# Attention with both heads' shares transposed in 32x32 blocks and moved by DMA; constants loaded in the order of use; GpSimd writes the normalised rows

## The chip, the cores and the metric

The program runs on one core of one Trainium2 chip. The metric is the device time of one execution in microseconds. The engines are TensorE (PE, whose weight loads stand apart as PEld), VectorE (DVE), ScalarE (ACT), GpSimd (POOL) and SyncE (SP), which here only issues DMAs.

## What is computed

The reference is a chain of two layers over 16 sequences of 512 tokens, 128 channels wide, each sub-layer on normalised rows and added to the stream x:

```
x1 = x  + mamba(layernorm(x))                 # state space scan, 256 inner channels, 16 states
x2 = x1 + experts8(layernorm(x1))             # best of 8 experts
xn = rms_norm(layernorm(x2)); q, k, v = xn @ w_qkv     # 16 heads of 64
x3 = x2 + concat_h(softmax(q_h k_h^T / 8) v_h) @ w_out
x4 = x3 + experts48(layernorm(x3))            # 48 experts, each takes its top tokens
```

The kernel computes this in three stages, one after the other: the scan with the first experts, the attention, and the choice and the run of the 48 experts. The change touches the beginning of the first stage and the whole of the second.

## The kernel before

**The attention, `attention` (L883).** All 16 sequences are written out in a row, each with 8 pairs of heads and 4 tiles of 128 queries for each pair: 32 units for a sequence, 512 in all. The unit is g, its pair j = g // 4. For each unit:

- TensorE makes the scores of both heads, 128 queries by 512 keys each (`score`, L1406), into one of two buffers of `s_ps`. It may do so once the exponentials of the unit two before are out of that buffer (`exped`).
- VectorE takes the largest of each row (`maxes`, L1240), ScalarE makes the exponentials of head 0 and head 1 with their sums (`exps`, L1113), VectorE inverts the sums (`invert`, L1245).
- The shares `probs` are divided by their sums (`even`): head 1 always by GpSimd (L1073), head 0 by GpSimd in even units (L1076) and by ScalarE in odd ones (L1120).
- The shares must be turned so that the keys lie on the partitions. Head 0 goes through TensorE (`turn`, L1415, four transposes into `pt_ps`) and ScalarE, which copies the result to `probs_t` (`turn_half`, L1126). Head 1 goes through VectorE, which transposes blocks of 32x32 into `blocks` (`block_turn`, L1252), and once the four units of a pair are done, 16 DMAs of 64 KB from SP put the blocks in their places in `moved_t` (`move`, L1031), a double buffer.
- TensorE multiplies both with v (`weigh`, L1429), LAG = 8 units later.

The projections q, k, v of the next pair and the work on the whole sequence share one PSUM bank, `m_ps`. VectorE copies q, k and v out of it (L1227, L1231, L1236), so they go one after the other: q at g % 4 == 3, k at 0, v at 1. The sequence before is finished during the present one: `out_project` (L1438, 64 matmuls in the trace for each sequence) at g = AT_PROJECT = 10, for which VectorE's `residual` (L1258) waits; then the statistics of the rows, GpSimd's root (L1063), VectorE's `row_norm` (L1270), `row_turn`, `logits` and the sort keys of the logits. `norm_step` k = 0 to 4 prepares the next sequence, step 4 being the normalised rows `xn` on VectorE (L1220).

Every engine has one instruction stream in program order, so a wait holds up all that is behind it. SP's stream is: for each pair, wait for `blocked` (all four units turned) and for `summed` (the `moved_t` buffer free), issue 16 DMAs; once in a sequence also the two stores of `store`, of which VectorE's `logit_copy` waits for the first (`x3_stored`).

**The beginning, `mamba_and_experts`.** SP issues the load of the first sequence and 20 loads of constants, all on one semaphore `loaded`; ScalarE, VectorE and TensorE wait for all 21. Then the first sequence is normalised (GpSimd), projected, convolved and gated, and its steps `delta` and inputs `du` made by ScalarE and GpSimd, before VectorE's first scan (L688).

Of the kernel before, what the change touches and what calls it, by code (L numbers as in the profile page):

```python
# [18 lines left out]
P = 128  # L19
# [7 lines left out]
TAPS = 4  # L27
# [44 lines left out]
def mamba_and_experts(nc, c, cst, x_all, decay_home, hc_home, NB):  # L72
# [7 lines left out]
    with ExitStack() as ctx:  # L80
# [6 lines left out]
        def sem(name):  # L87
# [29 lines left out]

        stats = sb("stats", [P, TPB, 6], F32)
# [59 lines left out]
        loaded = sem("loaded")  # L178
        x_loaded = sem("x_loaded")
# [23 lines left out]
        soft_done = sem("soft_done")  # L203
        ser_done = sem("ser_done")
# [34 lines left out]
        NLOAD = 20  # L239
        loads = [(w_in[:, :, :], cst["w_in"]), (w_out[:, :, :], cst["w_out"]), (w_xp[:, :, :], cst["w_xp"]),  # L240
                 (w_dt[:, :, :], cst["w_dt"]), (conv_w[:, :, :], cst["conv_w"]), (conv_b[:, :], cst["conv_b"]),
                 (dt_b[:, :], cst["dt_b"]), (skip[:, :], cst["skip"]), (a_log[:, :, :], cst["a_log"]),
                 (pick_b[:, :, :], cst["pick_b"]), (pick_e[:, :, :], cst["pick_e"]),
                 (ident_b[:, :], cst["ident_b"]), (ident_f[:, :], cst["ident_f"]), (w_gate[:, :], cst["w_gate"]),
                 (b_gate[:, :], cst["b_gate"].partition_broadcast(P)), (w1[:, :, :], cst["w1"]),
                 (b1[:, :], cst["b1"]), (w2[:, :, :], cst["w2"]), (b2[:, :], cst["b2"]),
                 (rank8[:, :], cst["rank8"])]
        assert len(loads) == NLOAD
# [16 lines left out]
        def _(sp):  # L265
            sp.dma_start(x_all[:, 0:TPB, :], x_dram[:, 0:TPB, :]).then_inc(loaded, 16)
            for dst, src in loads:
                sp.dma_start(dst, src).then_inc(loaded, 16)
# [26 lines left out]
        def _(pool):  # L295
# [5 lines left out]
            pool.wait_ge(prepared, 6)  # L301
# [12 lines left out]
            def half_series(s):  # L314

                pool.wait_ge(soft_done, 5 * s + 4)
                pool.tensor_tensor(ser[:, :, :], ser[:, :, :], ex[:, :, :], ALU.mult).then_inc(ser_done, 1)

            def deltas(s, par):
                pool.wait_ge(lp_done, s + 1)  # L320
                pool.wait_ge(soft_done, 5 * s + 2)
# [65 lines left out]
            normalise(0)  # L387
            half_series(0)
            deltas(0, 0)
            dus(0, 0)  # L390
# [13 lines left out]
        def _(act):  # L404
            act.wait_ge(loaded, 16 * (NLOAD + 1))
            act.activation(a_exp[:, :, :], a_log[:, :, :], ACT.Exp).then_inc(prepared, 1)
            act.wait_ge(prepared, 6)
# [52 lines left out]
            def soft_exp(s):  # L460
# [3 lines left out]
                act.activation(dt_raw[:, :, :], dt_v[:, :, :], ACT.Relu).then_inc(soft_done, 1)  # L464
                act.wait_ge(soft_done, 5 * s + 1)
                act.activation(ex[:, :, :], ex[:, :, :], ACT.Exp, scale=-1.0).then_inc(soft_done, 1)

            def soft_half(s):
                act.wait_ge(soft_done, 5 * s + 3)
# [3 lines left out]
            def soft_ln(s):  # L473
                act.wait_ge(soft_done, 5 * s + 3)
# [45 lines left out]
            def sequence(i, par, prep, post, tail):  # L520
                for n in range(NST):
# [26 lines left out]
                    if prep:  # L548
# [4 lines left out]
                        if n == 9:  # L553
                            soft_exp(i + 1)
                            soft_half(i + 1)
                    if post:
                        mix_copy(i - 1) if n == 3 else None
                        choice_copies(i - 1) if n == 7 else None

            norm_flip(0)  # L560
# [6 lines left out]
            proj_copy(0, 0)  # L567
            dt_copy(0)
# [3 lines left out]
            soft_ln(0)  # L572
            for n in range(3):
                decays(0, n, 0)
# [15 lines left out]
        def _(dve):  # L590
            dve.wait_ge(loaded, 16 * (NLOAD + 1))
            dve.wait_ge(prepared, 6)
            dve.tensor_scalar(a_neg[:, :, :], a_exp[:, :, :], -1.0, None, ALU.mult).then_inc(v_const, 1)
            dve.tensor_copy(scal[:, 0:8], conv_w[:, :, :].rearrange("p a b -> p (a b)")).then_inc(v_const, 1)
            dve.tensor_copy(scal[:, 8:10], conv_b[:, :]).then_inc(v_const, 1)
            dve.tensor_copy(scal[:, 10:12], dt_b[:, :]).then_inc(v_const, 1)
# [1559 lines left out]
```

## Time and profile before

| | us |
|---|---|
| median of 3 runs (lowest, highest) | 3572.11 (3563.35, 3572.82) |
| the profiled execution | 3567.54 |
| its span in the trace | 3565.7 |
| PE busy over the span | 3057.8 (86%) |
| DVE, ACT, POOL busy | 2648.7 (74%), 2320.6 (65%), 2364.4 (66%) |
| first attention scores to last GpSimd share | 1204 to 3012 |

The profiled execution is 1.8 us longer than its span. The page cuts the span into 40 slices of 89 us and gives the busy share of each engine in tenths; the attention is slices 14 to 34. A group row gives the line, engine, operation, what is written and read, how often, the busy time and mean length, and the idle time of that engine before it with who ended it.

### The profile page before, as it was taken

What the parts mean: (1) busy time and instruction counts of PE and PEld (TensorE: products, weight loads), DVE (VectorE), ACT (ScalarE), POOL (GpSimd) and SP (SyncE); (2) the same over time, 40 slices, a digit from 0 to 9 for tenths busy, and PEclk for the clock granted to TensorE, in tenths of its full rate; (3) what the DMA queues carried; (4) which work ended last, traced back from release to release, by engine and by line L of the source; (5) the groups of instructions that cost most, each with busy time, mean ns of one, the idle gap of its engine ahead of it and who ended that gap; (6) DMA issues with size and microseconds to landing.
All of it is one profiled execution on the core that took longest, in us unless ns stands there. A gap on an engine that the chain in (4) does not pass through costs nothing. (4 is left out here: it accounts for less than half of the span.)

```text
span 3565.7 us, 65520 instructions
## 1 busy us (share of the span) xinstructions
PE 3057.8 (86%) x23361; PEld 2072.5 (58%) x23361; DVE 2648.7 (74%) x4195; ACT 2320.6 (65%) x4485; POOL 2364.4 (66%) x1534
## 2 busy tenths in 40 slices
PE   3788888888887799999999999999999998547775
PEld 1344444444443577777777777777777776435543
DVE  4999999999997477777777777777777775786541
ACT  5788888888884476666666676666666675015543
POOL 3778778777775376667766676666766675007776
PEclk9999999999999899999999999999999999888887
DMA  3100100100100133333333333333333333104443
GB/s 123 41 30 24 37 34 24 36 30 30 36 31 7 43 83 79 80 80 81 79 81 80 78 82 80 81 80 75 85 80 79 79 83 78 39 6 80 89 93 67
DMA packets 173749, 222.90 MB, mean 63 GB/s; under 512 B 50336, under 2 KB 88992, under 8 KB 173344
## 3 DMA queue, kind: packets, MB, share of 16 engines
q1 hardware_dynamic: 155040, 204.28, 21.7%
q0 software_dynamic: 18432, 14.95, 2.9%
q8 instruction: 170, 2.79, 0.4%
q14 instruction: 107, 0.88, 0.1%
HBM read 68.34 MB, written 16.52 MB: 24 GB/s over the span
## 5 line engine op out<-in xcount | busy, mean ns | idle before, releaser
L1073 POOL TENSOR_SCALAR b_probs<-b_probs,b_inv 128x512 f32<-128x512 f32 x512 | 801.9, 1566 | 578.7 <-DVE b_inv L1245 578.7
L1113 ACT ACTIVATE b_probs<-b_s_ps,b_neg_max 128x512 f32<-128x512 f32 x1024 | 695.3, 694 | 456.2 <-DVE b_neg_max L1240 456.2
L341 POOL TENSOR_TENSOR choice_place<-a_h,a_c_row 128x1024 f32<-128x1024 f32 x256 | 545.6, 2134 | 233.7 <-DVE a_h L688 228.5
L1240 DVE TENSOR_REDUCE b_neg_max<-b_s_ps 128x2 f32<-128x1024 f32 x512 | 601.6, 1216 | 46.5 <-PE b_s_ps L1406 46.5
L688 DVE TENSOR_TENSOR_SCAN a_h<-key_home,a_drive 128x1024 f32<-128x1024 f32 x256 | 584.5, 2283 | 25.3
L783 PE MATMUL a_y_ps<-choice_place,a_ident_f 128*128 128x512 f32 x1024 | 509.6, 621 | 107.8 <-POOL choice_place L341 95.7
L1406 PE MATMUL b_s_ps<-b_k_t,b_q_t 64*128 64x256 f32 x4096 | 514.3, 390 | 2.7 <-ACT b_probs L1113 2.7
L1429 PEld LDWEIGHTS b_o_ps<-b_probs_t,b_v 128*64 128x64 f32 x4096 | 444.3, 138 | 121.3 <-issue 104.4
L1429 PE MATMUL b_o_ps<-b_probs_t,b_v 128*64 128x128 f32 x4096 | 505.8, 277 | 7.3 <-DMA b_moved_t<-b_blocks 6.0
L1429 PE MATMUL b_o_ps<-b_moved_t,b_v 128*64 128x128 f32 x4096 | 505.8, 277 | 0.0
L1406 PEld LDWEIGHTS b_s_ps<-b_k_t,b_q_t 64*128 64x128 f32 x4096 | 375.8, 187 | 151.2 <-ACT b_probs L1113 65.7
L1429 PEld LDWEIGHTS b_o_ps<-b_moved_t,b_v 128*64 128x64 f32 x4096 | 444.3, 138 | 0.0
L1126 ACT ACTIVATE b_probs_t<-b_pt_ps 128x512 f32<-128x512 f32 x512 | 306.3, 598 | 151.3 <-PE b_pt_ps L1415 151.3
L1076 POOL TENSOR_SCALAR b_probs<-b_probs,b_inv 128x512 f32<-128x512 f32 x256 | 400.4, 1564 | 0.0
L1415 PE MATMUL b_pt_ps<-attention_ident,b_probs 128*128 128x128 f32 x2048 | 335.1, 286 | 42.3 <-POOL b_probs L1076 38.7
L1252 DVE STREAM_TRANSPOSE b_blocks<-b_probs 128x512 f32<-128x512 f32 x512 | 356.0, 696 | 2.3 <-POOL b_probs L1073 2.3
L783 PEld LDWEIGHTS a_y_ps<-choice_place,a_ident_f 128*128 128x128 f32 x1024 | 183.3, 192 | 299.9 <-POOL choice_place L341 148.0
L681 DVE TENSOR_TENSOR a_drive<-a_du,a_b_ps 128x1024 f32<-128x1024 f32 x256 | 314.2, 1227 | 45.7 <-PE a_b_ps L776 18.4
L1415 PEld LDWEIGHTS b_pt_ps<-attention_ident,b_probs 128*128 128x128 f32 x2048 | 214.6, 141 | 179.6 <-POOL b_probs L1076 93.8
L1245 DVE RECIPROCAL b_inv<-b_sums 128x2 f32<-128x2 f32 x512 | 80.2, 159 | 240.1 <-ACT b_probs L1113 240.1
L482 ACT ACTIVATE key_home<-a_delta,a_a_neg 128x512 f32<-128x512 bf16 x256 | 183.2, 716 | 70.0 <-DVE a_h L688 62.4
L1113 ACT ACTIVATION_READ_ACCUMULATOR b_probs<-b_s_ps,b_neg_max 128x1 f32 x1024 | 215.4, 210 | 0.0
(230 smaller groups left out, 5144.2 us busy)
## 6 DMA issues: line engine op xcount, KB each, us to landing
b_moved_t<-b_blocks SPq DMA_DIRECT2D x2048, 64.0 KB, 2.0
a_c_row<-a_c_rows SPq DMA_DIRECT2D x64, 512.0 KB, 3.6
c_w<-in_e_w SPq DMA_DIRECT2D x48, 256.0 KB, 2.6
out<-x_all SPq DMA_DIRECT2D x16, 256.0 KB, 2.6
token_rows<-b_xl SPq DMA_DIRECT2D x16, 256.0 KB, 3.1
c_w<-in_e_w SPq DMA_DIRECT2D x48, 64.0 KB, 2.6
token_rows<-x_all SPq DMA_DIRECT2D x1, 1536.0 KB, 12.5
c_xg<-token_rows,c_slot_token POOLq DMA_INDIRECT x96, 2.7
```

What stands on the lines that cost most here:

```text
L341: pool.tensor_tensor(hc[:, n % 2, :, :], h[:, n % 4, :, :], c_row[:, n, :].unsqueeze(1).to_broadcast([P, 2, SEQ]), ALU.mult).then_inc(hc_m ...
L681: dve.tensor_tensor(drive[:, :, :], du[:, par, :, :], b_ps[:, :].unsqueeze(1).to_broadcast([P, 2, SEQ]), ALU.mult).then_inc(drove, 1)
L688: dve.tensor_tensor_scan(h[:, n % 4, :, :].rearrange("p a b -> p (a b)"), decay[:, n % 4, :, :].rearrange("p a b -> p (a b)"), drive[:, :, ...
L783: ins = pe.matmul(y_ps[:, k, :], ident_f[:, :], hc[:, n % 2, k, :], start=n == 0, stop=n == NST - 1)
L1073: pool.tensor_scalar(probs[:, g % 4, 1, :], probs[:, g % 4, 1, :], inv[:, g % 4, 1:2], None, ALU.mult).then_inc(evened_second, 1)
L1076: pool.tensor_scalar(probs[:, g % 4, 0, :], probs[:, g % 4, 0, :], inv[:, g % 4, 0:1], None, ALU.mult).then_inc(evened_first, 1)
L1113: ins = act.activation(probs[:, g % 4, h, :], s_ps[:, g % 2, h, :], ACT.Exp, bias=neg_max[:, g % 2, h:h + 1], accum_out=sums[:, g % 2, h:h ...
L1240: dve.tensor_reduce(neg_max[:, g % 2, :], s_ps[:, g % 2, :, :], AX.X, ALU.max, negate=True).then_inc(maxed, 1)
L1252: dve.transpose(blocks[:, n % 2, :, g % 4, :, :].rearrange("p k t q -> p t k q"), probs[:, g % 4, 1, :].rearrange("p (t k c) -> p t k c", ...
L1406: ins = pe.matmul(s_ps[:, g % 2, h, cols], q_t[own_rows, j % 2, t * P:(t + 1) * P], k_t[own_rows, j % 2, cols], start=half == 0, stop=half ...
L1415: ins = pe.transpose(pt_ps[:, g % 2, kt, :], probs[:, g % 4, 0, kt * P:(kt + 1) * P], ident[:, :])
L1429: ins = pe.matmul(o_ps[h * DH:(h + 1) * DH, t * P:(t + 1) * P], v[:, j % V_RING, kt, h * DH:(h + 1) * DH], shares, start=kt == 0, stop=kt ...
```

## The change

**Both heads are turned alike.** `block_turn` transposes head 1 and then head 0, `blocks` and `moved_t` get a head dimension, and each of the 16 DMAs of a pair moves 32 rows of 4 KB where it moved 32 of 2 KB. `turn`, `turn_half`, `probs_t` and the PSUM of `pt_ps` go. GpSimd divides head 0 in three units of four (ScalarE in the fourth). The freed PSUM gives `o_ps` a second buffer and q and v a bank of their own, `qv_ps`; k and the rest keep `m_ps`. q, k and v are copied out by ScalarE. TensorE's stream goes by steps of two units: scores, products with v, projections.

**GpSimd writes the normalised rows** `xn` (`normalise`) and `xl` (`row_norm`) in VectorE's place. The work on the sequence before comes two units later (AT_PROJECT 12, AT_ROW_FLIP 16, AT_LOGITS 20); SP's stores come after the moves of pair 3 where they came after pair 2.

**The beginning.** The constants come in three groups with semaphores of their own, so that each engine waits only for what it needs; VectorE makes the first normalised rows, the first series, delta and du; the tables of ScalarE for sigmoid and exp are loaded ahead by a dummy activation; the Relu comes after the exponential in all sequences.

```diff
@@ attention
-        probs_t = sb("probs_t", [P, T_RING, TPB, P])
-        blocks = sb("blocks", [P, 2, TPB, TPB, TPB, BLOCK])
-        moved_t = sb("moved_t", [P, 2, TPB, TPB, TPB, BLOCK])
+        blocks = sb("blocks", [P, 2, TPB, 2, TPB, TPB, BLOCK])
+        moved_t = sb("moved_t", [P, 2, TPB, 2, TPB, TPB, BLOCK])
...
-        pt_ps = pb("pt_ps", [P, 2, TPB, P])
-        o_ps = pb("o_ps", [P, SEQ])
+        o_ps = pb("o_ps", [P, 2, SEQ])
+        qv_ps = pb("qv_ps", [P, SEQ])
...
+            def normalise(n):
+                pool.wait_ge(scale_made, n + 1)
+                pool.wait_ge(flipped, n) if n else None
+                for t in range(TPB):
+                    ins = pool.tensor_scalar(xn[:, t, :], tiles(n)[:, t, :], moments[:, t, 0:1],
+                                             xscale[:, t:t + 1], ALU.subtract, ALU.mult)
...
-                if g % 2 == 0:
+                if g % 4 != 1:
                     pool.tensor_scalar(probs[:, g % 4, 0, :], probs[:, g % 4, 0, :], inv[:, g % 4, 0:1], None,
                                        ALU.mult).then_inc(evened_first, 1)
...
@@ block_turn (VectorE)
+                for h in (1, 0):
+                    if h == 1:
+                        dve.wait_ge(evened_second, i * NU + g + 1)
+                    elif g % 4 == 1:
+                        dve.wait_ge(evened_act, n + 1)
+                    else:
+                        dve.wait_ge(evened_first, 3 * n + 1 + max(g % 4 - 1, 0))
+                    ins = dve.transpose(blocks[:, n % 2, :, h, g % 4, :, :].rearrange("p k t q -> p t k q"),
+                                        probs[:, g % 4, h, :].rearrange("p (t k c) -> p t k c", t=TPB, c=BLOCK))
+                ins.then_inc(blocked, 1)
...
@@ beginning
-            dve.wait_ge(loaded, 16 * (NLOAD + 1))
+            dve.wait_ge(x_first, 16)
             sums(0)
+            constants_made()
+            first_norm()
             silu(0)
+            first_series()
             log_part(0)
+            first_delta()
```

**The order of VectorE's instructions** where `residual` takes its place, in the second sequence. Before (`b_q_t`, `b_k_t`, `b_v` are the copies of the projections; `x2` after a row counts instructions):

```order
L1240 TENSOR_REDUCE b_neg_max<-b_s_ps 128x2 x2
L1252 STREAM_TRANSPOSE b_blocks<-b_probs 128x4x4x32
L1258 TENSOR_TENSOR x_all<-x_all,b_m_ps 128x512
L1245 RECIPROCAL b_inv<-b_sums 128x2 x2
L1252 STREAM_TRANSPOSE b_blocks<-b_probs 128x4x4x32
L1227 TENSOR_SCALAR b_q_t<-b_m_ps 128x512
L1186 BN_STATS b_stats<-x_all 128x6 x4
L1193 BN_AGGR b_moments<-b_stats 128x2 x4
L1240 TENSOR_REDUCE b_neg_max<-b_s_ps 128x2 x2
```

and with the change:

```order
L1312 TENSOR_REDUCE b_neg_max<-b_s_ps 128x2 x2
L1330 STREAM_TRANSPOSE b_blocks<-b_probs 128x4x4x32 x2
L1317 RECIPROCAL b_inv<-b_sums 128x2
L1336 TENSOR_TENSOR x_all<-x_all,b_m_ps 128x512
L1330 STREAM_TRANSPOSE b_blocks<-b_probs 128x4x4x32 x2
L1317 RECIPROCAL b_inv<-b_sums 128x2
L1278 BN_STATS b_stats<-x_all 128x6 x4
L1285 BN_AGGR b_moments<-b_stats 128x2 x4
L1312 TENSOR_REDUCE b_neg_max<-b_s_ps 128x2 x2
```

Each unit now has two transposes, no copy of a projection stands between them, and one of the two reciprocals of a step lies behind the residual.

**TensorE** at the same place, with the change (`x16` is the product of two units with v, `x32` the output projection; in the rows before, four transposes of `b_probs` stood ahead of each projection and one unit's products were rows of their own):

```order
L1448 MATMUL b_s_ps<-b_k_t,b_q_t 128x256 x8
L1462 MATMUL b_o_ps<-b_moved_t,b_v 64x128 x16
L1434 MATMUL b_qv_ps<-attention_w_v,b_xn_t 128x128 x4
L1471 MATMUL b_m_ps<-attention_w_o,b_o_t 128x128 x32
L1448 MATMUL b_s_ps<-b_k_t,b_q_t 128x256 x8
L1462 MATMUL b_o_ps<-b_moved_t,b_v 64x128 x16
L1423 MATMUL b_qv_ps<-b_xn_t,attention_w_q 128x512
L1428 MATMUL b_m_ps<-b_xn_t,attention_w_k 128x512
```

The output projection stands between the scores of one step and those of the next, behind v.

**GpSimd** in the second sequence, with the change (`L1137` is head 1, `L1140` head 0):

```order
L1137 TENSOR_SCALAR b_probs<-b_probs,b_inv 128x512 x2
L1140 TENSOR_SCALAR b_probs<-b_probs,b_inv 128x512
L1137 TENSOR_SCALAR b_probs<-b_probs,b_inv 128x512
L1140 TENSOR_SCALAR b_probs<-b_probs,b_inv 128x512
L1103 TENSOR_TENSOR b_var_eps<-b_moments,b_eps_t 128x4
L1105 TENSOR_TENSOR b_rstd<-b_var_eps,b_m_half 128x4
L1129 TENSOR_SCALAR b_xl<-x_all,b_moments,b_rstd 128x128 x4
L1137 TENSOR_SCALAR b_probs<-b_probs,b_inv 128x512
```

Seven divisions for four units stand where six stood, and the four rows of `b_xl` follow the root.

## Rows read from the trace of the kernel before

**Rows 1.** The page: the span, and the 40 slices of PE and its granted clock
```profile
span 3565.7 us, 65520 instructions
...
PE   3788888888887799999999999999999998547775
...
PEclk9999999999999899999999999999999999888887
```

**Rows 2.** Busy time in a stretch (columns PE, PEld, DVE, ACT, POOL, clock, DMA share, GB/s)
```profile
1800.00:2256.50 456.50, 443.62 (x4305) 342.51 (x4302) 336.00 (x642) 304.09 (x745) 312.92 (x214) 1.00 0.33 80
```

**Rows 3.** One line's instructions from 1700 us on: first and last start
```profile
L1108 ACT ACTIVATE b_xn_t<-b_m_ps,b_gain x5: 706/708/708, 1752.8 to 2207.6; 128x512 f32<-128x512 f32 x5
```

**Rows 4.** Groups of that stretch (busy us, mean ns of one, idle before)
```profile
L1073 POOL TENSOR_SCALAR b_probs<-b_probs,b_inv 128x512 f32<-128x512 f32 x129 | 202.0, 1566 | 143.0 <-DVE b_inv L1245 143.0
L1240 DVE TENSOR_REDUCE b_neg_max<-b_s_ps 128x2 f32<-128x1024 f32 x129 | 151.6, 1216 | 11.7 <-PE b_s_ps L1406 11.7
L1252 DVE STREAM_TRANSPOSE b_blocks<-b_probs 128x512 f32<-128x512 f32 x128 | 89.0, 696 | 0.0
L1415 PE MATMUL b_pt_ps<-attention_ident,b_probs 128*128 128x128 f32 x513 | 84.2, 286 | 9.5 <-POOL b_probs L1076 8.6
L1126 ACT ACTIVATE b_probs_t<-b_pt_ps 128x512 f32<-128x512 f32 x128 | 76.5, 598 | 38.1 <-PE b_pt_ps L1415 38.1
...
L1438 PE MATMUL b_m_ps<-attention_w_o,b_o_t 128*128 128x128 f32 x256 | 29.2, 275 | 0.0
L1227 DVE TENSOR_SCALAR b_q_t<-b_m_ps 128x512 f32<-128x512 f32 x32 | 21.3, 667 | 12.7 <-PE b_m_ps L1381 12.7
...
L1270 DVE TENSOR_SCALAR b_xl<-x_all,b_moments,b_rstd 128x128 f32<-128x128 f32 x16 | 5.0, 456 | 0.0
```

**Rows 5.** Instructions in order of time: scores, maxima, first turn, exponentials
```profile
2001.69 2.00 PE L1406 MATMUL b_s_ps<-b_k_t,b_q_t 64*128 64x256 f32 x16
...
2002.87 2.35 DVE L1240 TENSOR_REDUCE b_neg_max<-b_s_ps 128x2 f32<-128x1024 f32 x2 [0.38 <-PE b_s_ps L1406]
2003.61 0.42 PEld L1415 LDWEIGHTS b_pt_ps<-attention_ident,b_probs 128*128 128x128 f32 x4 [0.33 <-issue]
...
2006.10 0.17 DVE L1245 RECIPROCAL b_inv<-b_sums 128x2 f32<-128x2 f32 x1 [0.25 <-ACT b_probs L1113]
...
2006.46 1.56 POOL L1073 TENSOR_SCALAR b_probs<-b_probs,b_inv 128x512 f32<-128x512 f32 x1 [2.04 <-DVE b_inv L1245]
```

**Rows 6.** SP's issues in order of time, start and length: first and last of one pair
```profile
2081.53 0.51 SPq L1031 DMA_DIRECT2D b_moved_t<-b_blocks  x1
...
2091.95 0.59 SPq L1031 DMA_DIRECT2D b_moved_t<-b_blocks  x1
```

**Rows 7.** DMA issues (KB each, median us from issue to landing), and four issues of 512 KB
```profile
b_moved_t<-b_blocks SPq DMA_DIRECT2D x2048, 64.0 KB, 2.0
...
39.96 1.76 SPq L283 DMA_DIRECT2D a_c_row<-a_c_rows  x4
```

**Rows 8.** VectorE's residual: length, and its engine's idle time before it
```profile
L1258 DVE TENSOR_TENSOR x_all<-x_all,b_m_ps x16: 686/687/687, 1354.9 to 3041.0; 128x512 f32<-128x512 f32 x16
...
  PE b_m_ps L1438: 112.2, 16
```

**Rows 9.** The beginning in order of time
```profile
17.75 0.87 DVE L607 BATCH_NORM_STATS2 a_stats<-x_all 128x6 f32<-128x128 f32 x4
22.91 0.58 PE L735 MATMUL a_wide<-a_ident_b,a_xn 128*128 128x128 bf16 x4 [22.91 <-POOL a_xn L312]
33.37 1.28 ACT L437 ACT_TABLE_LOAD   x1
42.68 1.04 ACT L464 ACTIVATE a_dt_raw<-a_dt_v 128x1024 bf16<-128x1024 bf16 x1
50.95 2.11 POOL L323 TENSOR_TENSOR a_delta<-a_dt_raw,a_lp 128x1024 bf16<-128x1024 bf16 x1 [1.36 <-DVE a_lp L625]
56.63 2.29 DVE L688 TENSOR_TENSOR_SCAN a_h<-key_home,a_drive 128x1024 f32<-128x1024 f32 x1
```

More of the change, by code:

```diff
@@ L1158, in sequence @@
                             o_copy(i - 1, NPAIR + j)
[L1159 to L1162 removed]
+                    else:
+                        j = g // 4 + 1
+                        if j < NPAIR:
+                            v_copy(i, j)
+                        elif more:
+                            v_copy(i + 1, 0)
+                        if g == AT_ROW_FLIP and not first:
+                            row_flip(i - 1)
+                        if g == AT_FLIP and more:
+                            norm_flip(i + 1)
+            norm_flip(0)
+            q_copy(0, 0)
+            k_copy(0, 0)
+            v_copy(0, 0)
+            q_copy(0, 1)
+            k_copy(0, 1)
             for g in range(2):
@@ L1409, in score @@
                 ins.then_inc(scored, 1)
-            def turn(i, g, first):
-                pe.wait_ge(evened_act if g % 2 else evened_first, (i * NU + g) // 2 + 1)
-                pe.wait_ge(turned_out, i * NU + g - 1) if not first or g >= 2 else None
-                for kt in range(TPB):
-                    ins = pe.transpose(pt_ps[:, g % 2, kt, :], probs[:, g % 4, 0, kt * P:(kt + 1) * P], ident[:, :])
-                ins.then_inc(turned, 1)
             def weigh(i, g):
@@ L1492, in misc @@
-                if g == AT_FLIP and more:
-                    norm_turn(i + 1)
+                        project_v(i + 1, 0, n + 1)
+                    if not first and g in (AT_PROJECT, AT_ROW_FLIP, AT_LOGITS):
+                        pe.wait_ge(k_out, n + 1)
+                        out_project(i - 1) if g == AT_PROJECT else None
+                        row_turn(i - 1) if g == AT_ROW_FLIP else None
+                        logits(i - 1) if g == AT_LOGITS else None
+                    if g == AT_FLIP and more:
+                        norm_turn(i + 1, k_out, n + 1)
@@ L1502, in sequence @@
                             score(i + 1, ahead - NU, False)
-                    turn(i, g, first)
-                    misc(i, g, first, more)
-                    for behind in (g - LAG, g - LAG + 1) if g % 2 == 0 else ():
+                    for behind in (g - LAG, g - LAG + 1):
                         if behind >= 0:
```

381 lines of the change are left out of this document (185 added, 196 removed).

## The prediction, on record before the result

> **What bounds the kernel now.** I read the 40 slices first [rows 1]: in the attention, slices 14 to 34, TensorE stands at nine tenths or more throughout, at a granted clock of nine tenths or more, its upper level of 2.4 GHz. Then the middle of the attention by engines [rows 2]: of 456.5 us TensorE is busy 443.6 and idle 12.9, VectorE busy 336.0, ScalarE 304.1, GpSimd 312.9. So this half of the kernel lasts as long as TensorE's stream. The same instruction returns once in a sequence: five starts, 1752.8 to 2207.6, are four sequences of **113.7 us** [rows 3]. The 456.5 us are thus four sequences, 32 pairs of heads, 128 units. The groups of that stretch [rows 4] give the prices, the rows in order of time [rows 5] the path of one step, SP's rows [rows 6, 7] the moves. The beginning [rows 9] is a bare chain in which nothing overlaps.
>
> **TensorE, ScalarE, VectorE.** TensorE loses the turns, 128 in the stretch. They cost at most their busy time and the idle ahead of them, 84.2 + 9.5 us [rows 4]; at least the 0.42 us that the four weight loads of one take [rows 5], 54 us for 128, since their matmuls overlap what comes next. What is left of 443.6 is 359 to 390, or 90 to 97 us for a sequence; I take **93**. ScalarE loses 76.5 us of copies and a quarter of the divisions, and gains 96 copies of projections at the 598 ns of L1126, 57 us: below 285 in the stretch, 71 for a sequence, no bound. VectorE gains 128 transposes, 89.0 us, and loses three times the 21.3 us of L1227 and twice the 5.0 us of L1270 at most: 336.0 + 89.0 - 63.9 - 10.0 = 351, **88** for a sequence.
>
> **GpSimd.** It divides seven shares for a pair where it divided six: 32 more in the stretch at 1.566 us are 50.1. The normalised rows are 32 writes of 128x128 more. No row shows one on GpSimd. A quarter of the 128x512 division is 0.39 us, the least; twice VectorE's 0.456 us [rows 4], 0.91, I take for the most, since two operations are done where the division does one. I take 0.47, near the quarter, as the divisions are the nearest row: 15.0 us. Sum 312.9 + 50.1 + 15.0 = 378, **94.5** for a sequence (94 to 98). GpSimd is then the longest stream by a hair.
>
> The Trainium skill, GPSIMD Engine Reference, section "Performance versus the Vector engine", gives an elementwise operation on GpSimd 1.96 times VectorE's time and advises VectorE for elementwise work. By that factor each write would be an estimated 0.89 us and the sequence 3.4 us longer, 54 us over the kernel.
>
> **SP.** 16 issues for a pair go from 2081.53 to 2092.54 [rows 6], 11.0 us, 0.69 for one, and the bytes of each double. An issue of 512 KB takes 0.44 [rows 7], so bytes don't lengthen it; 16 of them, and the same number of rows, stay 11.0 us: **88** for a sequence. A 64 KB move lands after 2.0; for 128 KB I take 2.3.
>
> **What of this lies on the path.** Four streams of 88 to 94.5 cannot be perfectly laid over each other. Two places cost.
>
> First, the output projection. It is one block of 29.2 / 4 = 7.3 us on TensorE, and TensorE paid for it already. Now GpSimd waits through it. VectorE's `residual` waits for its end; 112.2 us of idle in 16 [rows 8] were free while TensorE was the bound. With the change the residual stands ahead of the second unit's transposes and reciprocal. Time from the start of the scores of that step: a step of TensorE is (93 - 7.3) / 16 = 5.4 us on average, and one with v alone about 0.5 less, 4.9; the projection ends at 12.2; residual 0.7, two transposes 1.4, and 0.4 from a reciprocal's start to GpSimd's [rows 5] make 14.7. GpSimd got the first unit of that step at 4.8 (2001.69 to 2006.46 [rows 5]) and is done with its two divisions at 7.9, or at 10 if it was behind by what the two score buffers allow. It idles 4.7 to 6.8 us; I take **5.5**.
>
> Second, the loop of the moves: from a pair's last transpose 11.0 of issues, 2.3 to land, 3.0 for products and v (4.9 less 1.9 of scores), 1.2 to the maxima, 2.35 for them, four transposes of 0.7, together 22.7 us for two pairs, 91 for a sequence. It is no bound on the mean, but it takes slack from a loop of 94.5; with VectorE's key and statistics instructions in between I add **2**.
>
> So 94.5 + 5.5 + 2 = **102 us for a sequence** against 113.7, 11.7 less, 187 us for 16. The lead-in and the tail of the attention keep their lengths within 3 us.
>
> **The beginning.** The first statistics start at 17.75, when all 21 loads have landed, TensorE's first turn at 22.91 [rows 9]. With the change VectorE needs x alone, and six small loads for the constants: seven issues of 0.45 and 2 to 3 us to land make 6, constants 2, four writes of rows under 2: the turn at about 10, **13** earlier (10 to 15). Behind it the two tables of 1.28 go off the chain, the second perhaps not wholly, 2.4; the Relu, 1.04; delta and du of 2.11 each fall to at most 1.4 (twice the 0.69 of a 512-column VectorE operation [rows 8]), with their shorter waits 2.4. Together **19** (13 to 22). The first scan comes at 37.6 where it was 56.6. The order of the Relu in the steady scan stage I cost at nothing, as it only changes place within ScalarE's share.
>
> Sum: 3567.5 - 187 - 19 = 3361.5. The profiled execution is 4.6 below the median of the runs, so against that the forecast is **3366**.
>
> **The rivals.** *The streams lie over each other:* GpSimd has enough queued to pass the projection, and 94.5 stands. For it: o_ps, q and v have buffers of their own now. Against: two score buffers are all that GpSimd can be behind. 16 x 19.2 = 307 and 19 off: 3246. Chance 0.17. *My forecast*, 98 to 106 for a sequence, 3302 to 3430: 0.58. *Waits add up:* GpSimd's writes at 0.9 (3.4 more) and the store of x. It is issued behind the moves of pair 3, so it lands 11.0 + 0.6 + 2.6 to 4.5 after their release, while `logit_copy` comes five units later, 5/32 of 102 = 15.9: they touch, and VectorE may wait 2 us there. 106 to 113 for a sequence, 3430 to 3540: 0.15.
>
> *The moves become the bound, and the kernel slower.* SP's issues are longer than the loads' (0.69 against 0.44), for a reason the trace does not show; if it grows with the row's length, SP decides. The point is 14.2 us for a pair, 0.89 for an issue. At 0.95 a sequence is 122 us: 16 x 8 = 133 more, 19 less, 3686. For: no row shows a move between two places of SBUF with rows of 4 KB. Against: the 512 KB issues, and a DMA share of 0.33 [rows 2], at most 0.75 when doubled in 102 us. The Trainium skill, VectorE: DVE Perf Modes, "Rules for kernel authors", sends a full 128x128 transpose to TensorE, as VectorE only turns blocks of 32x32; by that rule head 0 was better off before, and the time would go this rival's way. Chance 0.10 for this case with its approach to 14.2: slower 0.06, no change 0.01, a small gain 0.03.
>
> **How the numbers follow.** Predicted is the likeliest case. From 3250 to 3500 lies all but the lower end of the first rival, the last of the third, and the fourth, not quite 2 in 10. About 0.3%, 11 us, is what a measurement tells from no change here. Faster: 0.17 + 0.58 + 0.15 + 0.03 = 0.93; within 0.01; slower 0.06.
>
> **What would show it.** The first scan at 37 to 40 us. A sequence of 98 to 106 us between two `xn_t`. GpSimd busy 90 to 95% of it, TensorE about as much with idle ahead of the products (for the moves) and of the scores; VectorE 85%. Idle of GpSimd of 5 us once in a sequence, ended by the reciprocal behind the residual. SP's 16 issues still 11 us. The writes of the normalised rows near 0.47 us. The forecast is wrong if GpSimd shows no such idle, if the issues exceed 0.8 us, or if the longest stream is below nine tenths busy in every stretch.

## The result and the profile after

| | before | after |
|---|---|---|
| median of 3 runs (lowest, highest), us | 3572.11 (3563.35, 3572.82) | 3477.73 (3476.13, 3481.43) |
| ratio of the two, 95% interval | | 0.9745 [0.9719, 0.9771] |
| span of the profiled execution | 3565.7 | 3474.3 |

The change saves 94 us. The forecast was 206, to 3366; its range (3250 to 3500) holds the result. So more than half of the gain that was worked out is missing. The page of the changed kernel:

```profile
span 3474.3 us, 60273 instructions
...
PE 2843.4 (82%) x21244; PEld 1890.8 (54%) x21313; DVE 2674.2 (77%) x4202; ACT 2182.7 (63%) x4231; POOL 2648.4 (76%) x1785
...
PE   4788888888888698889889898899988887457775
```

Against [rows 1], where TensorE stands at 9 all through the attention, eights and nines now stand mixed. The middle of the attention by engines (columns as in [rows 2]):

```profile
1800.00:2256.00 456.00, 409.73 (x3938) 306.69 (x3934) 358.01 (x674) 282.16 (x713) 404.05 (x292) 0.99 0.70 161
```

The line that returns once in a sequence, as [rows 3]:

```profile
L1177 ACT ACTIVATE b_xn_t<-b_m_ps,b_gain x7: 706/707/708, 1703.0 to 2356.4; 128x512 f32<-128x512 f32 x7
```

Six sequences in 653.4 us are **108.9 us a sequence**, against 113.7 before and 102 in the forecast. Busy time of a sequence is the row's share of 456 times 108.9: TensorE 97.8, GpSimd 96.5, VectorE 85.5, ScalarE 67.4. In this stretch no engine is nine tenths busy any more. TensorE paid 110.5 before (443.6 of 456.5 times 113.7), so 12.7 went, and only 4.8 of them reached the period. The groups that the forecast priced (busy, mean ns, idle before):

```profile
L1137 POOL TENSOR_SCALAR b_probs<-b_probs,b_inv 128x512 f32<-128x512 f32 x135 | 210.5, 1563 | 50.4 <-DVE b_inv L1317 50.2
...
L1448 PE MATMUL b_s_ps<-b_k_t,b_q_t 64*128 64x256 f32 x1072 | 146.7, 406 | 30.6 <-ACT b_probs L1182 29.5
L1462 PE MATMUL b_o_ps<-b_moved_t,b_v 128*64 128x128 f32 x2142 | 132.5, 277 | 15.6 <-DMA b_moved_t<-b_blocks 15.4
...
L1211 ACT ACTIVATE b_o_t<-b_o_ps 128x512 f32<-128x512 f32 x34 | 20.9, 613 | 50.6 <-PE b_m_ps L1471 50.6
...
L1119 POOL TENSOR_SCALAR b_xn<-x_all,b_moments,b_xscale 128x128 f32<-128x128 f32 x20 | 15.8, 796 | 0.0
...
L1129 POOL TENSOR_SCALAR b_xl<-x_all,b_moments,b_rstd 128x128 f32<-128x128 f32 x16 | 12.5, 792 | 1.0 <-POOL b_rstd L1105 1.0
```

The fourth row is what the forecast did not have. ScalarE, with the smallest share of busy time, stands 50.6 us, 12.6 for each of the four sequences, ahead of `b_o_t`, waiting for TensorE's *output projection* (L1471). GpSimd stands 50.2 us ahead of its divisions, for VectorE's reciprocal. The two belong together. In the table of waits over the whole kernel (us in total, times, longest) three rows of the attention go together, with longest waits of 11 to 14 us: ScalarE for the projection, VectorE for ScalarE's exponentials, GpSimd for VectorE's reciprocal.

```profile
POOL b_probs L1137 <- DVE b_inv L1317: 211.1, 51, 13.3
ACT b_o_t L1211 <- PE b_m_ps L1471: 187.7, 15, 13.6
...
DVE b_inv L1317 <- ACT b_probs L1182: 166.2, 17, 11.6
```

And one of these places in order of time, all engines:

```profile
1864.28 0.60 ACT L1199 ACTIVATE b_k_t<-b_m_ps 128x512 f32<-128x512 f32 x1
...
1865.35 2.36 DVE L1312 TENSOR_REDUCE b_neg_max<-b_s_ps 128x2 f32<-128x1024 f32 x2 [0.41 <-PE b_s_ps L1448]
...
1867.20 1.57 POOL L1137 TENSOR_SCALAR b_probs<-b_probs,b_inv 128x512 f32<-128x512 f32 x1
...
1868.99 7.31 PE L1471 MATMUL b_m_ps<-attention_w_o,b_o_t 128*128 128x128 f32 x64
...
1876.40 0.60 ACT L1211 ACTIVATE b_o_t<-b_o_ps 128x512 f32<-128x512 f32 x1 [11.52 <-PE b_m_ps L1471]
...
1877.50 0.68 ACT L1182 ACTIVATE b_probs<-b_s_ps,b_neg_max 128x512 f32<-128x512 f32 x1
...
1878.97 0.17 DVE L1317 RECIPROCAL b_inv<-b_sums 128x2 f32<-128x2 f32 x1 [10.05 <-ACT b_probs L1182]
...
1879.05 0.67 DVE L1336 TENSOR_TENSOR x_all<-x_all,b_m_ps 128x512 f32<-128x512 f32 x1
...
1879.34 1.56 POOL L1137 TENSOR_SCALAR b_probs<-b_probs,b_inv 128x512 f32<-128x512 f32 x1 [10.57 <-DVE b_inv L1317]
```

ScalarE is done with `k` at 1864.88 and its next instruction is `o_copy` of pair 0. That writes `o_t`, of which there is one, so it waits for `projected`: the output projection of the sequence before must have read the old contents. TensorE starts that projection only at 1868.99. Behind `o_copy` in ScalarE's stream are the exponentials of the next two units. Their maxima were ready at 1867.71, but they start at 1877.50, and with them VectorE's reciprocal and GpSimd's division. By the time the residual comes (1879.05), it needs to wait for nothing.

The order of ScalarE's instructions there with the change, and the semaphores that each waits for:

```
670 L1199 ACTIVATE b_k_t<-b_m_ps 128x512 [waits b_k_made]
671 L1211 ACTIVATE b_o_t<-b_o_ps 128x512 [waits b_projected,b_summed]
672 L1189 ACTIVATE b_probs<-b_probs,b_inv 128x512 [waits b_inverted]
673 L1182 ACTIVATE b_probs,b_sums<-b_s_ps,b_neg_max 128x512 [waits b_maxed]
```

Before, `o_copy` of pair 0 stood at g = 11 and the projection on TensorE at g = 10. The change moved AT_PROJECT from 10 to 12, and ScalarE's steps of two units moved the copy to g = 10. So the one came to stand two units ahead of the other. Both waits are old, and the line of `o_copy` that waits for `projected` is the same in both kernels; it is no line of the diff. The wait drains the pipeline once in each of 15 sequences.

### The profile page after: what moved, and what is told of

Same layout as the page of the kernel before. It is cut to its first block and busy times, and to the rows that moved or that the text cites. A ratio compares the mean times of both kernels' runs of the same rounds, so it can differ in the third digit from the quotient of the medians.

```text
span 3474.3 us, 60273 instructions
## 1 busy us (share of the span) xinstructions
PE 2843.4 (82%) x21244; PEld 1890.8 (54%) x21313; DVE 2674.2 (77%) x4202; ACT 2182.7 (63%) x4231; POOL 2648.4 (76%) x1785
## 5 line engine op out<-in xcount | busy, mean ns | idle before, releaser
L1137 POOL TENSOR_SCALAR b_probs<-b_probs,b_inv 128x512 f32<-128x512 f32 x512 | 798.2, 1562 | 211.6 <-DVE b_inv L1317 211.1
L1330 DVE STREAM_TRANSPOSE b_blocks<-b_probs 128x512 f32<-128x512 f32 x1024 | 672.9, 689 | 160.0 <-POOL b_probs L1140 79.2
L1448 PE MATMUL b_s_ps<-b_k_t,b_q_t 64*128 64x256 f32 x4096 | 557.0, 406 | 113.8 <-ACT b_probs L1182 109.4
L1140 POOL TENSOR_SCALAR b_probs<-b_probs,b_inv 128x512 f32<-128x512 f32 x384 | 599.4, 1561 | 0.0
L1448 PEld LDWEIGHTS b_s_ps<-b_k_t,b_q_t 64*128 64x128 f32 x4096 | 384.7, 193 | 299.9 <-ACT b_probs L1182 180.6
L1705 POOL DMA_INDIRECT c_xg<-token_rows,c_slot_token x96 | 108.6, 1132 | 161.5 <-DVE c_slot_token L2005 132.5
L1211 ACT ACTIVATE b_o_t<-b_o_ps 128x512 f32<-128x512 f32 x128 | 78.4, 613 | 212.6 <-PE b_m_ps L1471 187.7
L1723 POOL DMA_INDIRECT out<-c_yw,c_slot_token x96 | 163.3, 1701 | 55.1 <-issue 24.8
L1317 DVE RECIPROCAL b_inv<-b_sums 128x2 f32<-128x2 f32 x512 | 63.4, 124 | 166.2 <-ACT b_probs L1182 166.2
L1756 ACT ACTIVATE c_hid<-c_h_ps,choice_b 128x256 f32<-128x256 f32 x192 | 88.0, 472 | 156.6 <-PE c_h_ps L1844 155.7
L496 ACT ACTIVATE key_home<-a_delta,a_a_neg 128x511 f32<-128x511 bf16 x256 | 180.9, 706 | 0.0
```

Source lines behind the costliest of these rows:

```text
L1137: pool.tensor_scalar(probs[:, g % 4, 1, :], probs[:, g % 4, 1, :], inv[:, g % 4, 1:2], None, ALU.mult).then_inc(evened_second, 1)
L1140: pool.tensor_scalar(probs[:, g % 4, 0, :], probs[:, g % 4, 0, :], inv[:, g % 4, 0:1], None, ALU.mult).then_inc(evened_first, 1)
L1330: ins = dve.transpose(blocks[:, n % 2, :, h, g % 4, :, :].rearrange("p k t q -> p t k q"), probs[:, g % 4, h, :].rearrange("p (t k c) -> p ...
L1448: ins = pe.matmul(s_ps[:, g % 2, h, cols], q_t[own_rows, j % 2, t * P:(t + 1) * P], k_t[own_rows, j % 2, cols], start=half == 0, stop=half ...
L1723: pool.indirect_dma_start(out=out, out_offset=bass.IndirectOffsetOnAxis(ap=slot_token[:, e, h:h + 1], axis=0), in_=yw[:, e % 4, h, :], in_ ...
```

## The experiments

Ratios are medians against the kernel before, measured beside it; a difference between two variants is one of medians (e1 to e4, e5 to e8 and e9 to e12 were each measured with a kernel before of their own, of 3568.68, 3566.22 and 3570.10). An interval of a variant reaches about 0.0017 to each side, some 6 us. "A sequence" is the mean distance of two `xn_t` over 10 to 12 sequences; for the change it is that of the row above, over 6 (over 11, from 1484.6 to 2685.8, it is 109.2).

| run | us | ratio [95%] | a sequence |
|---|---|---|---|
| the change | 3477.73 | 0.9745 [0.9719, 0.9771] | 108.9 |
| e1: old beginning | 3497.98 | 0.9802 [0.9785, 0.9818] | 109.4 |
| e2: ninth slot for `o_t` | 3417.82 | 0.9575 [0.9559, 0.9591] | 105.8 |
| e3: rows on VectorE | 3451.52 | 0.9674 [0.9657, 0.9692] | 108.2 |
| e4: e2 and e3 | 3410.99 | 0.9556 [0.954, 0.9572] | 105.2 |
| e5: e4, half of the moves | 3355.61 | 0.9413 [0.9397, 0.9428] | 102.4 |
| e6: e4, a quarter of the output projection | 3317.65 | 0.9303 [0.9288, 0.9319] | 100.0 |
| e7: e4, a quarter of the moves issued by ScalarE | 3376.91 | 0.9472 [0.9456, 0.9488] | 103.5 |
| e8: e4, ScalarE divides head 0 in 2 units of 4 | 3361.53 | 0.9423 [0.9407, 0.9439] | 102.1 |
| e9: e2, residual one unit later | 3377.98 | 0.9468 [0.9452, 0.9484] | 102.6 |
| e10: e2, ScalarE divides in 2 units of 4 | 3362.88 | 0.9426 [0.941, 0.9442] | 101.6 |
| e11: all of these, rows on VectorE | 3318.92 | 0.9291 [0.9275, 0.9306] | 99.8 |
| e12: all of these, rows on GpSimd | 3291.06 | 0.9217 [0.9202, 0.9233] | 97.7 |

### e1: the beginning by itself

The first stage is taken whole from the kernel before, the attention from the change.

```diff
@@ mamba_and_experts
-            dve.wait_ge(x_first, 16)
+            dve.wait_ge(loaded, 16 * (NLOAD + 1))
             sums(0)
-            constants_made()
-            first_norm()
             silu(0)
-            first_series()
             log_part(0)
-            first_delta()
```

> The attention of the change behind the beginning of the kernel before. If the two parts are independent and the beginning is worth the 20.0 us by which the first scan comes earlier (56.63 to 36.59), this takes 20 us more than the change: a span of about 3494. If the loads in order also help or hurt later (c rows and attention weights meet the load of x), it differs from that by over 5 us.

Measured 3497.98, 20.3 above the change. The new beginning is worth what the timeline shows (20.0, below) and the attention does not depend on it (109.4 us a sequence, 109.2 in the change). What is missing from the forecast is all in the attention.

### e2: a slot of its own for pair 0

Two theories of the missing gain stood at first. A: the drain at `o_copy` costs nearly all that it stands. B: the streams are so close that the time lost there is found again elsewhere. Here pair 0 of every second sequence goes to a ninth slot of `o_t`, so its copy needs no projection; the wait moves to pair 1.

```diff
-        o_t = sb("o_t", [P, HEADS // 2, SEQ])
+        o_t = sb("o_t", [P, HEADS // 2 + 1, SEQ])
...
+        def o_slot(i, j):
+            return NPAIR if j == 0 and i % 2 else j
...
-                if j == 0:
+                if j == 1:
                     act.wait_ge(projected, i) if not isinstance(i, int) or i else None
-                act.activation(o_t[:, j, :], o_ps[:, j % 2, :], ACT.Copy).then_inc(o_out, 1)
+                act.activation(o_t[:, o_slot(i, j), :], o_ps[:, j % 2, :], ACT.Copy).then_inc(o_out, 1)
...
```

> The change, with a ninth slot of o_t, used by the first pair of odd sequences, so that ScalarE's copy of that pair no longer waits for the output projection of the sequence before (the wait moves to the copy of pair 1, four units later). Theory A: that wait (187.7 us in 15) empties the pipeline, GpSimd idles 12 us at it where the residual alone would make it idle 5.5: 15 x 6.6 = 99 us less, a span of about 3375, the wait of L1211 gone. Theory B: VectorE's residual waits for the same projection, so the idle time only changes its name: under 20 us less.

3417.82, 60 less than the change (57 by the spans). The wait of `b_o_t` for the projection is gone from the table of waits of the stretch 1800 to 2256, and another stands there in its place:

```profile
POOL b_probs L1140 <- DVE b_inv L1320: 37.2, 15, 7.8
DVE x_all L1339 <- PE b_m_ps L1474: 33.2, 4, 8.9
```

So the drain is a cause, as A has it (B allowed under 20 us), but it has not the whole price that A gave it (99): now VectorE's residual waits for the projection, 8.3 us in each of the four sequences, and holds the second reciprocal and through it GpSimd. That is the wait that the prediction had described, and it had been covered by the longer one. GpSimd's wait for the reciprocal fell from 50.2 to 37.2 us in four sequences, 3.2 for each, and 3.1 left the period (3.4 against the 109.2 over 11 sequences). The slot gives back 60 of the 112 us by which the change missed its forecast of 3366.

### e3 and e4: the normalised rows back on VectorE

```diff
@@ VectorE, and the same lines taken from GpSimd
+            def normalise(n):
+                dve.wait_ge(scale_made, n + 1)
+                dve.wait_ge(flipped, n) if n else None
+                for t in range(TPB):
+                    ins = dve.tensor_scalar(xn[:, t, :], tiles(n)[:, t, :], moments[:, t, 0:1],
+                                            xscale[:, t:t + 1], ALU.subtract, ALU.mult)
...
+                        row_norm(i - 1) if g == AT_ROW_STATS + 2 else None
...
+                    if more and g == AT_XN + 1:
+                        normalise(i + 1)
```

e3 does this to the change, e4 to e2.

> The change, with the normalised rows xn and xl written by VectorE again (xl at unit 15, xn at 22). Theory A: GpSimd is the bound outside the projection; 8 writes of 0.79 us leave it, 6.3 us a sequence, 101 us in all: 3373. Theory B: another stream (TensorE with the moves, VectorE with 8 more instructions of 0.34 to 0.46) is as long: 40 us less or nothing.

> Both edits together. If both theories A hold and the places are apart, the savings add up: 200 us less than the change, 3275. If one bound lies close behind, the sum is short of that by over 50 us, and TensorE is then over 95% busy or idle behind the moves.

e3 gives 26 us, e4 only 7 beyond e2, at the edge of what the intervals tell. GpSimd is relieved of over 6 us a sequence (404.05 busy in the stretch with the change, 377.54 in e3), yet the sequence gets only 0.7 shorter (1.0 against 109.2). So GpSimd's busy time alone isn't what sets the period, and the 101 us that followed if it did fell: 26 us is the case of theory B. Two things limit this reading. The edit gives VectorE what it takes from GpSimd (374.07 busy in the stretch, 358.01 with the change), and no run relieved GpSimd of the rows without loading VectorE. And of the 23.5 us between the two spans only 12.7 lie ahead of the last `xn_t` (2795.3 in the change, 2782.6 in e3); 10.8 lie behind it, in the last sequence and what follows. e4 is 67 us below the change where its first case added up 200, so its second case holds; TensorE, 91.9% busy there, idles behind the moves. In e4 GpSimd idles 62.6 of 456 us. Its waits went up as its work went down:

```profile
ACT b_probs L1180 <- DVE b_neg_max L1327: 128.6, 71, 10.9
POOL b_probs L1140 <- DVE b_inv L1332: 61.8, 34, 7.4
...
DVE x_all L1351 <- PE b_m_ps L1491: 32.1, 4, 8.6
PEld b_o_ps L1482 <- DMA b_moved_t<-b_blocks: 29.1, 29, 2.2
```

(the waits of e4 in the same stretch.)

### e5 to e8: what is the bound then?

With the drain and the rows away, each remaining suspect was made smaller by itself, all from e4: the loop of the moves (e5, e7), the projection's block on TensorE (e6), the divisions (e8). e5 issues only 8 of the 16 moves from the third pair on, and e6 multiplies only 2 of the 8 pairs of heads with `w_out`, so both leave out part of the computation.

```diff
@@ e5
-                    for k in range(GROUPS):
+                    for k in range(a % 2, GROUPS, 2) if n >= 2 else range(GROUPS):
@@ e6
-                    for j in range(NPAIR):
+                    for j in (0, NPAIR - 1):
@@ e7 (SP three of four groups of partitions, ScalarE the fourth, before its v_copy)
-                    for k in range(GROUPS):
+                    for k in range(GROUPS - 1):
...
+                for a in range(GROUPS):
+                    k = GROUPS - 1
+                    act.dma_start(moved_t[k * BLOCK:(k + 1) * BLOCK, n % 2, a, :, :, :, :],
+                                  blocks[a * BLOCK:(a + 1) * BLOCK, n % 2, k, :, :, :, :]).then_inc(moved[n % 2], 16)
@@ e8 (GpSimd)
-                if g % 4 != 1:
+                if g % 2 == 0:
...
```

> The kernel with own slot and VectorE's rows (period 105.2 us a sequence), but from pair 2 on only 8 of a pair's 16 moves are issued, so part of moved_t keeps old shares. Theory M (the loop last transpose, 11 us of issues, 2.4 landing, products, scores, maxima, transposes is the bound away from the projection): its loop falls by 5.5 us for two pairs, and TensorE's waits for moves (47 us in 4.3 sequences) vanish: at least 10 us a sequence, 150 us less, 3260. Theory Q (VectorE, TensorE, GpSimd in their order of instructions are the bound, moves only fill slack): under 40 us less.

> The same base, but the output projection takes 2 of the 8 pairs (16 matmuls in place of 64, 1.8 us in place of 7.3). If everything queues behind it, 15 x 5.5 = 82 us less or more, 3327. If the other streams need its length to catch up, under 40.

> The same base, with 4 of a pair's 16 moves issued by ScalarE behind its exponentials, 12 by SP. Theory M: SP's part falls from 11 to 8.3 us, the loop by 1.3 us a pair, 10 a sequence: 100 to 150 less, if ScalarE's 4 issues (about 2.5 us of its 65% busy stream) stay in its slack. Theory Q: nothing, or slower by ScalarE's issues.

> The same base, with ScalarE dividing head 0 in two units of four as before, GpSimd six shares for a pair. GpSimd's stream falls by 12.5 us a sequence to about 78. Theory G (GpSimd still decides in its order): 50 to 150 less. Theory M or Q: under 30, since GpSimd already idles 14 us a sequence.

All four help: e5 by 55 us, e6 by 93, e7 by 34, e8 by 49. Neither side of e5's expectation holds: the moves are not *the* bound (that wanted 150), nor out of the way. e7 fits neither of its sides either (100 to 150, or nothing). e6 is the case in which all queues behind the projection (82 or more), and e8 lies just below the range in which GpSimd decides (50 to 150). e6 takes away 48 of the 64 matmuls that last 7.3 us, 5.5 us a sequence, and the sequence is 5.2 us shorter (105.2 to 100.0): what is taken off the projection's block comes off the period almost in full, as if all else queued behind it. e7 may pay a part back: a move lands after 3.1 us when SP issued it and 3.9 when ScalarE did, where it was 2.4, and ScalarE now loses time at issuing (`ACT b_v L1202 <- issue: 61.9, 36, 2.3` in the same stretch, 14 us a sequence, of an engine that had 37 to spare). e8 shows that relieving GpSimd of a division, 1.56 us a pair, 12.5 a sequence, is worth 3.1 a sequence, where relieving it of the rows was worth almost nothing in e4. I read the difference as one of place, which no run shows by itself: the divisions are a link in the chain of each unit (exponentials, division, transposes, moves, product), the rows stand beside it.

### e9: the residual behind both pairs of transposes

```diff
-                        residual(i - 1) if g == AT_PROJECT else None
+                        residual(i - 1) if g == AT_PROJECT + 1 else None
```

> The kernel with its own slot for o_t (3417.5 us span, 105.85 a sequence), with VectorE's residual one unit later, behind the transposes and the reciprocal of unit 15 instead of ahead of them. By the step of my prediction that puts GpSimd's idle time at the projection down to the residual (5.5 us foreseen, 7.8 at the longest measured), 5 us of it go: 75 less, 3342. Rival: the next maxima wait for scores that stand behind the projection on TensorE anyway, so the idle time moves to them: under 25 less.

3377.98, 40 less than e2 (45 by the spans), between the two cases (75, and under 25). The residual still waits as long, 32.2 us in the stretch, but it stands behind the second reciprocal of its step now, and what GpSimd waits for a reciprocal falls from 37.2 to 9.8 us:

```profile
POOL b_probs L1140 <- DVE b_inv L1320: 9.8, 16, 1.1
```

So this wait, the one that the prediction had put at 5.5 us, cost 3.2 a sequence with the drain gone. With the drain in place it did not arise: the residual waited once in the whole kernel (below). With both waits on the projection out of the way the change is at 3378, 100 us faster than it was.

### e10 to e12: together, and the rows once more

> Own slot, ScalarE dividing two of four units, and the normalised rows on GpSimd as in the change: against the same with VectorE's rows (3361.9) this tells what the move of the rows is worth once GpSimd has room. Theory: GpSimd has 20 us of slack a sequence, VectorE is the fuller stream, so the rows on GpSimd are as good or better: 3340 to 3362. Rival: a late row on GpSimd (0.8 us each in place of 0.34 to 0.57) delays the shares behind it: 3370 to 3400.

> Own slot, rows on VectorE, half of head 0's divisions on ScalarE, 4 of 16 moves issued by ScalarE, residual one unit later. From 3409.5, if the savings add: 48 + 33 + 60, 3270. ScalarE is then 75% busy; if it becomes the stream that others wait for, 3320.

> The same with the normalised rows on GpSimd. 3250 to 3280 if VectorE is then the fullest stream, 20 more than the one with VectorE's rows if GpSimd's longer writes delay the shares.

e10 is e8 with the rows on GpSimd, and as fast (3362.88, 3361.53), at the upper edge of its first range. e12 has the ninth slot, two queues, the later residual and the halved divisions, with the rows where the change put them. It is the fastest of all, 3291.06, 7.8% below the kernel before and 5.4% below the change. The same with the rows on VectorE (e11) is 28 us slower. e11 came out at its second number, 3320, but with ScalarE 70.7% busy where 75 was expected, and that others wait for ScalarE is not shown. e12 fits neither of its cases: above 3250 to 3280, and faster than e11 where the rival had it 20 slower. So the part "GpSimd makes the rows" costs 26 us in the kernel as changed (e3), 7 with the slot (e4), nothing with half the divisions gone (e10), and *saves* 28 once the other edits are in. The middle of the attention of e12, and its line that returns:

```profile
1800.00:2256.00 456.00, 445.33 (x4399) 339.67 (x4397) 393.49 (x753) 331.05 (x825) 392.48 (x288) 1.00 0.76 177
```

```profile
L1180 ACT ACTIVATE b_xn_t<-b_m_ps,b_gain x13: 679/682/685, 1460.2 to 2632.9; 128x512 f32<-128x512 f32 x13
```

TensorE is busy 98% (97% in the kernel before), 95.4 of 97.7 us a sequence. It bounds this version as it bounded the kernel before, at 15 us a sequence less.

## Why the prediction was right or wrong

**TensorE, 93 us a sequence.** It measured 97.8, above the 97 that was given as the upper end. Taking the turns off came out near the forecast; what it didn't have is that the scores grew. Before, in the groups of the same stretch:

```profile
L1406 PE MATMUL b_s_ps<-b_k_t,b_q_t 64*128 64x256 f32 x1040 | 129.8, 389 | 0.0
```

With 256 of them a sequence these are 32.0 us; the 146.7 us for 1072 of the change are 35.0. These 3.0 are most of the 4.8; the other 1.8 are within the bounds of the turns. The 3.0 came with idle time ahead of the scores: 406 ns for one behind 30.6 us of it, and in e12, where TensorE hardly waits, nearly the old price.

```profile
L1462 PE MATMUL b_s_ps<-b_k_t,b_q_t 64*128 64x256 f32 x1184 | 152.7, 392 | 3.8 <-ACT b_probs L1185 2.8
```

So I read most of them as a consequence of the waits and not as work. The term wasn't the longest in the sum, and it did not decide the time.

**GpSimd, 94.5.** Measured 96.5. The divisions kept their price (1563 ns, 1566 before). The writes of rows were mis-sized: 0.79 us for 128x128 where 0.47 was taken near the quarter of a division; the second bound, 0.91, was the near one. Eight writes a sequence at 0.32 more are 2.6 us. By e4, where these writes left GpSimd and the period fell by 0.6, little of them reached the time. The page of the Trainium skill that was weighed there, GPSIMD Engine Reference, section "Performance versus the Vector engine", with its factor of 1.96 had an estimated 0.89; the trace gives 0.79 over VectorE's 0.456 for `xl`, 1.74 times, and over its 0.326 for `xn` 2.4 times. The rule was closer than the row that I preferred.

**VectorE 88, ScalarE below 71.** Measured 85.5 and 67.4. Right within 3.

**SP, 11.0 us for a pair.** Right: 29 issues in 20.43 us are 0.70 for one, any wait between them included, 11.3 for 16, with rows of 4 KB as with rows of 2 KB. A move lands after 2.4 us (2.3 forecast). The first row is SP's in order of time, the second the DMA issues' of the page.

```profile
2054.86 20.43 SPq L1073 DMA_DIRECT2D b_moved_t<-b_blocks  x29
```

```profile
b_moved_t<-b_blocks SPq DMA_DIRECT2D x2048, 128.0 KB, 2.4
```

So the rival in which the moves made the kernel slower fell where it had to, at the length of an issue. The Trainium skill's rule behind it, VectorE: DVE Perf Modes, "Rules for kernel authors", a full 128x128 transpose to TensorE, would have left head 0 as it was; here the attention with head 0 through VectorE and DMAs is the faster one (2.0% of the kernel, e1), though no run split this from the rest of the change in the attention.

**The output projection, 5.5 us: the step that failed.** It let nothing but the residual wait for the projection, and worked out GpSimd's idle time from that. The residual hardly waited (27.4 us in one single wait, its engine's idle time below, against 16 waits before [rows 8]).

```profile
L1336 DVE TENSOR_TENSOR x_all<-x_all,b_m_ps x16: 665/666/686, 1333.3 to 2947.4; 128x512 f32<-128x512 f32 x16
...
  PE b_m_ps L1471: 27.4, 1
```

ScalarE's copy of pair 0 waits for the same end and holds more: the exponentials, so VectorE and GpSimd too. GpSimd's idle ended by the reciprocal was 12.6 us a sequence, not 5.5. The semaphore was in the kernel before, at a place where it cost nothing; I had followed the waits on the lines of the diff and not those on the event that the diff moved. e2 shows it: the slot alone gives 60 us. The path that was predicted exists, but behind this one: in e2 GpSimd stands up to 7.8 us at the reciprocal behind the residual.

**The loop of the moves, +2.** TensorE waits for moves (15.4 us in four sequences ahead of products, 3.9 for each), but GpSimd's own account closes without this term: 96.5 busy and 12.6 of that one wait are 109.1, and 108.9 was measured. The two errors, 7.1 of idle and 2.0 of busy time, less the 2, are 7.1, close to the 6.9 between 102 and 108.9; for 16 sequences 6.9 are 110 of the 115 us by which the profiled execution (3476.13) missed its 3361.5. This is an account of where GpSimd's time was, and e3 warns not to take it for a cause: 6.9 us a sequence off GpSimd's busy time moved the period by 0.7 to 1.0. What e2 shows to be the drain is 60 us; the other 52 to the forecast are given to no single term. Four streams of 85 to 98 us feed one another through buffers of two units, and time taken from one turns into waiting in it.

**The beginning, -19.** Right. The first scan starts at 36.59 (37.6 forecast, 56.63 in [rows 9]), the turn at 8.61 (about 10 forecast), and e1 gives 20.3 us for it.

```profile
3.75 0.87 DVE L628 BATCH_NORM_STATS2 a_stats<-x_all 128x6 f32<-128x128 f32 x4 [3.75 <-DMA x_all<-in_x]
...
8.61 0.59 PE L778 MATMUL a_wide<-a_ident_b,a_xn 128*128 128x128 bf16 x4 [8.61 <-DVE a_xn L733]
...
36.59 2.29 DVE L709 TENSOR_TENSOR_SCAN a_h<-key_home,a_drive 128x1024 f32<-128x1024 f32 x1
```

**The rivals.** "Waits add up" has the result (106 to 113 us a sequence, 3430 to 3540), but by its number and not by its mechanism. One of its two reasons, the writes at 0.9, was nearly so, and e4 shows that they hardly reached the period. Its other, the store of x, isn't in the table of waits of the stretch. What made the result, the drain, stands in none of the rivals, and that the wide range of 3250 to 3500 holds it is luck. "The streams lie over each other" is not what happened, and e12 shows what it takes: 97.7 us a sequence with four edits more. The mark set for being wrong, no stream nine tenths busy, was met in this stretch (TensorE 89.9%, GpSimd 88.6%), though some slices of the page still have TensorE at nine.

What stays open is how the rest is shared. e9 takes 6.9 us a sequence from GpSimd's waits and 3.2 from the period. The loop of the moves, the divisions and the block of the projection each gave something by themselves (e5 to e8), so no single one of them was the bound behind the drain.

## What to carry to other kernels

When an event is moved in one engine's order, look up every wait on its semaphore in the other engines' orders, also in lines that the diff leaves alone, and write down for each whether it now stands ahead of the event or behind it. Among streams of nearly equal length don't price a part of a change by the busy time that it moves: the rows on GpSimd cost 26 us, nothing, or saved 28 in the same kernel, depending on which chain was mended first. A serial block that everything waits for can cost its full length (here e6: 5.5 us less gave 5.2).

## What was not expected of the hardware

Some of VectorE's small operations became longer with the change, with the same shapes. First the kernel before, then the change, then e4, groups of the middle of the attention (busy us, mean ns):

```profile
L1220 DVE TENSOR_SCALAR b_xn<-x_all,b_moments,b_xscale 128x128 f32<-128x128 f32 x16 | 4.3, 326 | 0.0
...
L1299 DVE COPY key_home<-b_number 128x96 uint16<-128x96 uint16 x8 | 1.6, 201 | 0.0
...
L1293 DVE TENSOR_TENSOR b_number<-b_number,x_all 128x192 int32<-128x192 int32 x4 | 1.4, 358 | 0.1
```

```profile
L1330 DVE STREAM_TRANSPOSE b_blocks<-b_probs 128x512 f32<-128x512 f32 x270 | 177.5, 689 | 42.8 <-POOL b_probs L1140 21.3 <-POOL b_probs L1137 20.7 <-DMA b_moved_t<-b_blocks 0.2
...
L1363 DVE TENSOR_TENSOR b_number<-b_number,x_all 128x192 int32<-128x192 int32 x5 | 3.6, 726 | 0.2
L1369 DVE COPY key_home<-b_number 128x96 uint16<-128x96 uint16 x10 | 3.5, 352 | 0.0
```

```profile
L1312 DVE TENSOR_SCALAR b_xn<-x_all,b_moments,b_xscale 128x128 f32<-128x128 f32 x16 | 6.7, 570 | 0.0
```

The sum of two operands in SBUF went from 358 to 726 ns, the copy from 201 to 352, and the write of `xn` in e4 from 326 to 570. The transposes did not change (696 [rows 4], now 689), and GpSimd's divisions did not either in the mean (1566, 1563). How busy GpSimd is does not explain it: in e9 GpSimd is busier than in any other run (426.07 of 456 us), and the sum takes 359 ns. Where the two engines' instructions meet does. First `xn`, four instructions that overlap: in the kernel before GpSimd is idle from 1851.07 to 1852.87, in e4 it divides throughout.

```profile
1851.53 1.07 DVE L1220 TENSOR_SCALAR b_xn<-x_all,b_moments,b_xscale 128x128 f32<-128x128 f32 x4
```

```profile
1891.18 1.66 DVE L1312 TENSOR_SCALAR b_xn<-x_all,b_moments,b_xscale 128x128 f32<-128x128 f32 x4
```

Then the sum in two sequences of one kernel, e8, and in e9:

```profile
1866.77 1.56 POOL L1140 TENSOR_SCALAR b_probs<-b_probs,b_inv 128x512 f32<-128x512 f32 x1
1866.94 0.73 DVE L1377 TENSOR_TENSOR b_number<-b_number,x_all 128x192 int32<-128x192 int32 x1
...
1969.21 1.57 POOL L1143 TENSOR_SCALAR b_probs<-b_probs,b_inv 128x512 f32<-128x512 f32 x1
...
1970.05 0.36 DVE L1377 TENSOR_TENSOR b_number<-b_number,x_all 128x192 int32<-128x192 int32 x1
```

```profile
1871.90 0.36 DVE L1366 TENSOR_TENSOR b_number<-b_number,x_all 128x192 int32<-128x192 int32 x1
1871.91 1.78 POOL L1140 TENSOR_SCALAR b_probs<-b_probs,b_inv 128x512 f32<-128x512 f32 x1 [1.02 <-DVE b_inv L1320]
```

Begun 0.17 us behind GpSimd's division, the sum takes 0.73; begun 0.84 behind it, 0.36. Begun 0.01 ahead of it, it takes 0.36 and the division is the longer one, 1.78 in place of 1.56. All of some 220 such sums between 1300 and 2900 us in the fourteen traces are of one of these kinds: begun 0.16 to 0.18 us behind a division 0.72 or 0.73 us, begun 0.8 us or more behind GpSimd's last start 0.36, begun up to 0.02 ahead of a division 0.36 and the division 1.77 or 1.78. So the order in which the two engines begin decides which of them is held up, and the change made the first order the rule. The Trainium skill, SBUF — State Buffer, section "Who interferes with whom", says that VectorE's copies, its tensor_scalar and its two-operand forms with both inputs in SBUF can be blocked by GpSimd, and that an operation with a single input outside the fast modes can't; the rows agree with both, with the times above. It is little time here, 1 to 2 us a sequence, but it puts the gain of moving the rows back to VectorE (e3, e4) lower than 0.326 us a row lets one think.
